# Named table sets, the pooled mean from the pieces of x, three bits of the sedenion transform as sign products

## The chip, the cores and the metric

The kernel runs on one core of one Trainium2 chip. The metric is the device time of one launch in microseconds, the median of several runs; the profile is one further execution.

## What is computed

Eight images x of 192 channels and 48 x 48 positions pass through four layers. Cut to what matters here:

```python
# layer 0: selective scan over the 2304 positions, then an instance norm
xin, z = split(einsum(x_hwc, in_proj_w))
u = silu(depthwise_conv3x3(xin) + conv_b)
dt, Bp, Cp = split(u @ x_proj_w.T)
delta = softplus(dt @ dt_proj_w.T + dt_proj_b)
h_t = exp(delta_t * A) * h_(t-1) + delta_t * u_t * B_t          # 384 channels x 16 states
y_t = sum_s h_t * C_t + u_t * D
fused = fuse(out_proj(layernorm(y) * silu(z)))
x1 = x + (fused - mean(fused)) / sqrt(var(fused) + eps)
# layer 1: a masked depthwise convolution, its taps from the pooled mean
t = relu(bn(mean(x1) @ w1.T));  taps = t @ w2.T + b2             # 4 taps a channel survive the mask
x2 = conv3x3(x1, taps * MASK) + bias
# layer 2: mixing in frequency, then an MLP
x3 = x2 + ifft2(fc2(gelu(fc1(fft2(layernorm(x2))))))
x4 = x3 + mlp2(gelu(mlp1(layernorm(x3))))
# layer 3: windows of 4 x 4 positions, multiplied as sedenions of 16 parts, then an MLP
xw = get_window(layernorm(x4)) @ sedenion_full_weight(w_sed)
x5 = x4 + (gelu(reverse_window(xw)) @ proj_w + proj_b)
out = x5 + fc2(gelu(fc1(layernorm(x5))))
```

## The kernel before

**The pipeline.** Layers 1 to 3 of one image run beside layer 0 of the next. Layer 0 is cut into six pieces of eight rows (384 positions), so an image has six stages, S0 to S5; each is one block with a barrier at its end (`together`). `opening` fills the pipeline in eight blocks, `image` is called by a hardware loop for images 0 to 5 and then for 6 (no image after next) and 7 (layers 1 to 3 alone). `later_slice` says what a stage holds of layers 1 to 3:

- S0: `pooled_taps` (L936), `masked_convolution`, `rows_dft`, `columns` and the first of the frequency steps (`frequencies`, L1445 its gelu); between them `layer_norm` runs as norm_1
- S1: frequency steps; S2: the rest of them, `rows_inverse`, norm_2 and half of the MLP
- S3: the rest of the MLP, norm_3, `forward_transform`, `transformed_products`; S4: `corrections`, `project`; S5: norm_4 and the last MLP.

**Beside them, for each piece:** the scan (L673 makes the decays on ACT, L712, L737 and L717 are its step on DVE, two states each, and PE sums the states in L775; for a number of steps DVE adds the two states first, L722, so that PE has one product for two), `finish` of the piece scanned before (its layer norm, L851 to L861, and the gates), and `prepare` of the next (short convolution on DVE in L622 and L625, or a third of it on PE in L556; softplus in L602 to L608).

**The order of the work.** Each part is one generator for each engine that yields due times; `spread` and `bent` scale them, and the instructions of an engine are issued in the order of their due times. The tables behind that are `SHARES` (what part of a stage each unit of the later layers gets), `LAG` (how much later DVE is due), `BEND`, `SIDE` (finish, prepare), `ADDED` (scan steps that DVE adds in a stage), `INSTANCE` and `CONV_ON_PE` (stages whose short convolution is a third on PE). Every engine works through its own queue in order; a wait at its head holds what stands behind it.

**ACT's tables.** Before, the compiler puts a table load ahead of each activation whose function the loaded set lacks. Ln and Exp are taken from different sets, so each reciprocal square root (Ln in L851, L1151; Exp in L853, L1153) and each softplus (L606, L608) has a load between them.

**The pooled mean.** `pooled_taps` loads x into `xres`, DVE adds it to the normalised `fused` (L956, two halves), ACT copies each half and accumulates its mean (L973), PE multiplies by w1 and DVE makes t (L962 to L964); PE multiplies by w2 (L999), DVE adds the bias (L967), ACT builds eight diagonal matrices (L979), and the masked convolution's products (L1040) use them.

**norm_3 and the transform.** norm_3 takes statistics of every token (L1077, L1125 to L1132), ACT makes the deviation (L1151, L1153), DVE normalises 24 tiles (L1141), PE transposes them to channels (L1185, 48 a norm) and ACT evicts them by windows into `cw` (L1161, 24). `forward_transform` is a transform of sums and differences over the sixteen parts, four bits one after the other, each of four operations on DVE (L1553): the products (L1626) need all four. Behind the products stands the inverse transform, sixteen operations of the same line.

## Time and profile before

| what | value |
|---|---|
| median of 3 runs | 8749.03 us (8735.13 to 8753.6) |
| the profiled execution | 8732.88 us, span 8731.1 us |
| PE busy | 6947.3 us (80%) |
| DVE busy | 6740.0 us (77%) |
| ACT busy | 4539.4 us (52%) |
| POOL busy | 1063.7 us (12%) |
| mean granted clock of PE | 0.869 |

The times named here are of one execution, in microseconds from the span's start. Busy shares are means over stages with different limits; a stage is read from its own windows. The stages of one turn of the loop begin at 5013.2 (S0), 5206.1, 5363.6, 5529.6, 5709.7 and 5869.7 (S5), and the next turn at 6048.1. PE is the engine of matmuls, PEld its weight loads, DVE the vector engine, ACT the scalar engine.

### The profile page before, as it was taken

The numbers are of one execution on the slowest core, as the hardware profiler recorded it, in microseconds if no ns is written. First come the engines' busy times: TensorE is split into PE (matmuls) and PEld (weight loads), VectorE is DVE, ScalarE is ACT, GpSimd is POOL, SyncE is SP. The second block draws the span as 40 slices with busy tenths as digits, with TensorE's granted clock in tenths as the row PEclk, the third lists the DMA queues.
The fourth block names the chain that finished last, engine by engine and source line by source line (L and its number), as shares of the span: only waits on it lengthen the run. The fifth ranks groups of instructions, "written<-read, shape, count | busy, mean of one in ns | idle before, by whom it ended". The sixth has DMA issues, their size and how long they took to land. (4 is left out here: it accounts for less than half of the span.)

```text
span 8731.1 us, 83167 instructions
## 1 busy us (share of the span) xinstructions
PE 6947.3 (80%) x29716; PEld 4229.0 (48%) x29716; DVE 6740.0 (77%) x10055; ACT 4539.4 (52%) x7040; POOL 1063.7 (12%) x1262
## 2 busy tenths in 40 slices
PE   5777778887779788797787877888877988878779
PEld 3333325653357424663256532565335742466258
DVE  6999779877897868978699777987789786893041
ACT  2455565456545565455753656545654557533421
POOL 1111111111111111111111011111111111110000
PEclk7888889888889889898898988888888988988889
DMA  2222222222221212222122222212222121221110
GB/s 75 75 68 81 62 56 65 54 69 58 55 71 51 72 50 59 71 58 68 49 55 69 66 65 56 65 54 69 58 55 71 51 74 47 63 68 40 33 31 17
DMA packets 195309, 517.67 MB, mean 59 GB/s; under 512 B 16142, under 2 KB 75196, under 8 KB 189212
## 3 DMA queue, kind: packets, MB, share of 16 engines
q1 hardware_dynamic: 194876, 512.11, 21.3%
q8 instruction: 247, 4.05, 0.2%
q14 instruction: 186, 1.52, 0.1%
HBM read 434.20 MB, written 77.86 MB: 59 GB/s over the span
## 5 line engine op out<-in xcount | busy, mean ns | idle before, releaser
L737 DVE TENSOR_TENSOR_SCAN scan_work<-decay,state,scan_work 128x384 f32<-128x384 f32 x2304 | 2210.6, 1000 | 2.4
L775 PE MATMUL psum<-scan_work,ident 128*128 128x384 f32 x3378 | 1536.5, 569 | 534.5 <-DVE scan_work L722 320.9
L767 POOL COPY state<-scan_work 128x2 f32<-128x2 f32 x1152 | 1035.2, 899 | 6609.7 <-DVE scan_work L737 6609.7
L712 DVE TENSOR_TENSOR scan_work<-delta_u,b_and_c 128x768 f32<-128x768 f32 x1152 | 1090.9, 947 | 486.0 <-PE psum L775 311.2
L673 ACT ACTIVATE decay<-delta,A 128x384 f32<-128x384 f32 x2304 | 1206.1, 602 | 344.3 <-DVE scan_work L737 213.3
L775 PEld LDWEIGHTS psum<-scan_work,ident 128*128 128x128 f32 x3378 | 666.6, 215 | 1173.6 <-DVE scan_work L722 410.5
L717 DVE TENSOR_TENSOR scan_work<-scan_work,b_and_c 128x768 f32<-128x768 f32 x1152 | 1100.2, 955 | 38.7 <-POOL state L767 2.0
L1677 PE MATMUL psum<-arena 96*96 96x144 f32 x6016 | 793.1, 291 | 136.3 <-PEq L231 136.3
L1677 PEld LDWEIGHTS psum<-arena 96*96 96x96 f32 x6016 | 774.4, 167 | 204.6 <-issue 182.0
L1445 ACT ACTIVATE arena<-psum,fc1b 128x1104 f32<-128x1104 f32 (+1 forms) x400 | 472.6, 1181 | 349.9 <-PE psum L1412 348.8
L1412 PE MATMUL psum<-arena,fc_tiles 32*128 32x368 f32 (+1 forms) x2400 | 437.5, 618 | 266.8 <-ACT arena L1445 227.6
L625 DVE SCALAR_TENSOR_TENSOR u<-conv_in,conv_w,u 128x384 f32<-128x384 f32 x936 | 538.5, 606 | 0.1
L1261 DVE TENSOR_TENSOR arena<-psum,arena 96x192 f32<-96x192 f32 x384 | 133.1, 347 | 415.9 <-PE psum L1233 415.5
L1220 PE MATMUL psum<-arena,m 96*128 96x384 f32 x1152 | 402.8, 502 | 26.6 <-ACT arena L1251 15.7
L1220 PE MATMUL psum<-arena,f 96*128 96x384 f32 x1152 | 412.9, 508 | 4.6 <-ACT arena L1168 4.6
L1428 PE MATMUL psum<-arena,fc_tiles 128*32 128x368 f32 (+1 forms) x2400 | 395.2, 575 | 20.9 <-ACT arena L1445 20.9
L1412 PEld LDWEIGHTS psum<-arena,fc_tiles 32*128 32x128 f32 x2400 | 147.9, 216 | 544.5 <-ACT arena L1445 412.5
L1233 PE MATMUL psum<-m,arena 128*96 128x192 f32 x2304 | 399.0, 328 | 13.8 <-DVE arena L1261 13.8
L1233 PEld LDWEIGHTS psum<-m,arena 128*96 128x96 f32 x2304 | 373.4, 164 | 58.8 <-issue 46.6
L1233 PE MATMUL psum<-f,arena 128*96 128x192 f32 x2304 | 392.4, 327 | 0.0
L1233 PEld LDWEIGHTS psum<-f,arena 128*96 128x96 f32 x2304 | 375.2, 164 | 31.0 <-issue 19.6
L1553 DVE TENSOR_TENSOR arena<-arena 96x1152 f32<-96x1152 f32 x256 | 332.3, 1349 | 19.5 <-ACT arena L1634 18.2
(171 smaller groups left out, 9301.1 us busy)
## 6 DMA issues: line engine op xcount, KB each, us to landing
b_and_c<-bc_scratch SPq DMA_DIRECT2D x384, 768.0 KB, 5.1
arena<-w_hat_scratch SPq DMA_DIRECT2D x8, 2304.0 KB, 13.4
arena<-w_minus_scratch SPq DMA_DIRECT2D x40, 432.0 KB, 4.1
fused_scratch<-gates SPq DMA_DIRECT2D x48, 288.0 KB, 2.9
arena<-fused_scratch SPq DMA_DIRECT2D x8, 1728.0 KB, 10.0
arena<-in_x SPq DMA_DIRECT2D x8, 1728.0 KB, 14.1
spec_in_scratch<-arena SPq DMA_DIRECT2D x48, 288.0 KB, 3.8
arena<-spec_out_scratch SPq DMA_DIRECT2D x16, 864.0 KB, 10.0
```

What stands on the lines that cost most here:

```text
L625: nc.vector.scalar_tensor_tensor(acc, src, wt, acc, ALU.mult, ALU.add).then_inc(conv, 1)
L673: nc.scalar.activation(k.a[:, n % DEEP, sub, :], of.delta[:, m, :], ACT.Exp, scale=k.A[:, at:at + 1]).then_inc(sem, 1)
L712: nc.vector.tensor_tensor(k.hw[:, n % 3, :, :], piece.du[:, m, :].unsqueeze(1).to_broadcast([128, 2, TT]), k.bc[:, p % 2, 0, :, :], ALU.mu ...
L717: nc.vector.tensor_tensor(k.hw[:, n % 3, :, :], k.hw[:, n % 3, :, :], k.bc[:, (n // ND) % 2, 1, :, :], ALU.mult).then_inc(product if n in ...
L737: nc.vector.tensor_tensor_scan(k.hw[:, n % 3, sub, :], k.a[:, n % DEEP, sub, :], k.hw[:, n % 3, sub, :], k.state[:, at:at + 1], ALU.mult, ...
L767: nc.gpsimd.tensor_copy(k.state[:, m * NS + 2 * p:m * NS + 2 * p + 2], k.hw[:, n % 3, :, TT - 1]).then_inc(kept, 1)
L775: last = nc.tensor.matmul(piece.acc[m][:, 0:TT], k.t["ident"][:], k.hw[:, n % 3, sub, :], start=p == 0 and sub == 0, stop=p == NS // 2 - 1 ...
L1220: last = nc.tensor.matmul(k.P[:, n % 2, 0:Q], t[w1][:, kc, m * 128:m * 128 + 128], src[:, kc, 4 * (begin + j):4 * (begin + j) + 4, :].rear ...
L1233: last = nc.tensor.matmul(k.P[0:96, 2 + n % 2, 0:C], k.hid[:, j % 2, m, w * 96:w * 96 + 96], t[w2][:, m, :], start=m == 0, stop=m == NF - 1)
L1412: last = nc.tensor.matmul(k.P[:, t, 0:cols], k.W1[32 * t:32 * t + 32, at:at + 128], k.spec[32 * t:32 * t + 32, c0:c0 + cols], start=True, ...
L1445: nc.scalar.activation(k.fh[:, n % 2, :, 0:cols], k.P[:, 0:TILES, 0:cols], ACT.Gelu, bias=k.t["fc1b"][:, 0:1]).then_inc(gel, 1)
L1677: last = nc.tensor.matmul(k.P[0:96, n % 4, q * NW:q * NW + NW], k.wsed[:, kc, i ^ kk, mo * 96:mo * 96 + 96], k.cw[:, kc, i, :], start=m == ...
```

## The change

- **Named table sets.** `tables(name)` loads a set by name when another is loaded: one set that holds both Ln and Exp, and those of SiLU, GELU and Sqrt. Counted in the order of an image's six stages, there were 14, 26, 20, 18, 10 and 26 loads and are 8, 23, 15, 10, 7 and 22.
- **Pooled mean from the pieces.** `finish` makes on ACT the mean of the piece of x that it still holds (two copies of 96 x 384 with an accumulator), `instance_norm` sums these and adds the mean of the normalised `fused`, by four small operations on DVE. `pooled_taps` no longer copies x1: its small products start with the stage, the two x1 adds stand behind the taps on DVE, and x comes in two transfers, behind that of w2.
- **Three bits as sign products.** norm_3 issues for each pair of tokens' tiles, beside the four transposes to `cw`, eight products with a matrix of signs (`walsh`) into a second bank, and ACT evicts both, 48 pieces instead of 24. `forward_transform` keeps one bit, four operations on DVE instead of sixteen. `cw` stays the untransformed windows, which `corrections` needs.
- **New positions.** `SHARES`, `LAG`, `BEND`, `SIDE`; `ADDED` is 14 for S0 (19) and 24 for S3 (16); no stage has its short convolution on PE, where S0 had.
- Two semaphores of each layer norm become one.

```diff
+    def tables(self, name):
+        if self.loaded_tables != name:
+            self.nc.scalar.preload_act_table_set(name)
+            self.loaded_tables = name
...
@@ finish, scalar
+        yield .6
+        for kc in range(2):
+            part = piece.x[:, kc, 0:TT]
+            nc.scalar.activation(part, part, ACT.Copy, scale=1.0 / L, accum_out=k.x_sums[:, kc, j:j + 1]).then_inc(x_mean, 1)
@@ instance_norm, vector
+        dve.wait_ge(ended.x_mean, 2)
+        c.inc(nc.vector.tensor_reduce(k.pool[:], k.x_sums[:], AXX, ALU.add))
+        link(nc.vector.tensor_tensor(k.mv[:, 1, 0:2], k.mv[:, 0, 0:4:2], k.rs[:, 0:2], ALU.mult))
+        dve.wait_ge(rstd, 1)
+        link(nc.vector.tensor_tensor(k.mv[:, 1, 0:2], k.mv[:, 1, 0:2], shift, ALU.add))
+        c.inc(nc.vector.tensor_tensor(k.pool[:], k.pool[:], k.mv[:, 1, 0:2], ALU.add))
@@ pooled_taps
-        sp.dma_start(k.xres, k.d["x"][b].rearrange("(a p) n -> p a n", p=96)).then_inc(loaded, 16)
         sp.dma_start(k.w2, k.d["w2"]).then_inc(w2_in, 16)
+        for mo in range(2):
+            sp.dma_start(k.xres[:, mo, :], k.d["x"][b].rearrange("(a p) n -> p a n", p=96)[:, mo, :]).then_inc(x_in[mo], 16)
...
-        for mo in range(2):
-            yield .2 + .2 * mo
-            act.wait_ge(x1, mo + 1)
-            nc.scalar.activation(fused[:, mo, :].rearrange("p (r c) -> p r c", c=W), k.x1p[:, mo, 1:H + 1, 1:W + 1],
-                                 ACT.Copy, scale=1.0 / L, accum_out=k.pool[:, mo:mo + 1]).then_inc(pooled, 1)
+        yield .3
         dve.wait_ge(w_mm, 1)
         nc.vector.tensor_tensor(k.wts[:], k.P[0:96, 1, 0:8], t["b2"][:].rearrange("p a n -> p (a n)"), ALU.add).then_inc(taps, 1)
+        for mo in range(2):
+            yield .6 + .4 * mo
+            dve.wait_ge(x_in[mo], 16)
+            nc.vector.tensor_tensor(k.x1p[:, mo, 1:H + 1, 1:W + 1], fused[:, mo, :].rearrange("p (r c) -> p r c", c=W),
+                                    k.xres[:, mo, :].rearrange("p (r c) -> p r c", c=W), ALU.add).then_inc(x1, 1)
@@ layer_norm, scalar
         yield 0
+        k.tables(EXP_LN)
         act.wait_ge(merge, 6)
...
@@ layer_norm, tensor
             last.then_inc(tr, 1)
+            if windows is not None:
+                for kc in range(2):
+                    for odd in range(2):
+                        at = kc * C + odd * 96
+                        for w in range(2):
+                            last = nc.tensor.matmul(k.P[0:96, (2 * n + 1) % 4, at:at + 96], dst[:, 2 * n + w, kc * 96:kc * 96 + 96],
+                                                    k.t["walsh"][:, w * odd, :], start=w == 0, stop=w == 1)
+                last.then_inc(tr, 1)
@@ forward_transform, vector
-        yield from transform(dve, nc.vector, path, HALVES, done, 0, 1)
+        for m, at in enumerate(HALVES):
+            yield .5 * m
+            butterflies(nc.vector, k.wa, k.yw, BITS[1], at, done)
...
-ADDED = (19, 11, 11, 16, 24, 8)
+ADDED = (14, 11, 11, 24, 24, 8)
-CONV_ON_PE = (0,)
+CONV_ON_PE = ()
```

**Where it moves instructions.** DVE in S0, at t (`t_vec`) and the tap weights; the other names are the scan's. Before, the two adds of x1 (L956) stand ahead of these rows, with three scan steps between the second add and the tap weights:

```order
L717 TENSOR_TENSOR scan_work<-scan_work,b_and_c 128x768
L962 TENSOR_SCALAR t_vec<-psum,bn 48x1
L963 TENSOR_SCALAR t_vec<-t_vec,bn_rstd,bn 48x1
L964 TENSOR_SCALAR t_vec<-t_vec 48x1
L737 SCALAR_TENSOR_TENSOR scan_work<-decay,state,scan_work 128x384 x2
L722 TENSOR_TENSOR scan_work<-scan_work 128x384
L712 TENSOR_TENSOR scan_work<-delta_u,b_and_c 128x768
L967 TENSOR_TENSOR tap_weights<-psum,b 96x8
```

With the change, the same engine and place, and on to the first of the adds:

```order
L988 TENSOR_SCALAR t_vec<-t_vec,bn_rstd,bn 48x1
L989 TENSOR_SCALAR t_vec<-t_vec 48x1
L754 SCALAR_TENSOR_TENSOR scan_work<-decay,state,scan_work 128x384 x2
L729 TENSOR_TENSOR scan_work<-delta_u,b_and_c 128x768
L734 TENSOR_TENSOR scan_work<-scan_work,b_and_c 128x768
L992 TENSOR_TENSOR tap_weights<-psum,b 96x8
L754 SCALAR_TENSOR_TENSOR scan_work<-decay,state,scan_work 128x384 x2
L739 TENSOR_TENSOR scan_work<-scan_work 128x384
L729 TENSOR_TENSOR scan_work<-delta_u,b_and_c 128x768
L734 TENSOR_TENSOR scan_work<-scan_work,b_and_c 128x768
L754 SCALAR_TENSOR_TENSOR scan_work<-decay,state,scan_work 128x384 x2
L996 TENSOR_TENSOR arena<-arena 96x48x48
```

The tap weights now come ahead of both adds; the first stands two scan steps behind them, the second a step further on.

DVE in S3, from the last normalisation (96x192) to the front butterflies (the operations on `arena` of 96 x 1152 elements), between them the scan and the short convolution (`u`). Before:

```order
L1141 TENSOR_SCALAR arena<-arena,mean_var,rstd_tok 96x192 x6
L737 SCALAR_TENSOR_TENSOR scan_work<-decay,state,scan_work 128x384 x2
L722 TENSOR_TENSOR scan_work<-scan_work 128x384
L712 TENSOR_TENSOR scan_work<-delta_u,b_and_c 128x768
L1553 TENSOR_TENSOR arena<-arena 96x8x144 x2
L622 TENSOR_SCALAR u<-conv_in,conv_w,vec 128x384 x2
L1553 TENSOR_TENSOR arena<-arena 96x8x144 x2
L717 TENSOR_TENSOR scan_work<-scan_work,b_and_c 128x768
L622 TENSOR_SCALAR u<-conv_in,conv_w,vec 128x384
L1553 TENSOR_TENSOR arena<-arena 96x4x288 x2
```

With the change:

```order
L1165 TENSOR_SCALAR arena<-arena,mean_var,rstd_tok 96x192 x12
L739 TENSOR_TENSOR scan_work<-scan_work 128x384
L729 TENSOR_TENSOR scan_work<-delta_u,b_and_c 128x768
L734 TENSOR_TENSOR scan_work<-scan_work,b_and_c 128x768
L754 SCALAR_TENSOR_TENSOR scan_work<-decay,state,scan_work 128x384 x2
L637 TENSOR_SCALAR u<-conv_in,conv_w,vec 128x384
L1591 TENSOR_TENSOR arena<-arena 96x4x288 x2
L637 TENSOR_SCALAR u<-conv_in,conv_w,vec 128x384 x2
```

Before, a scan and its addition stand between the last normalisation and the first of sixteen butterflies; now a whole scan step and more of the short convolution stand ahead of the first of four.

PE in S3, at the transposes of norm_3 (`ident`), with the scan's products and `x_piece` of the next piece between. Before:

```order
L775 MATMUL psum<-scan_work,ident 128x384 x2
L1185 MATMUL psum<-ident,arena 96x96 x4
L823 MATMUL psum<-scan_y,w_out_fuse 96x384 x3
L1185 MATMUL psum<-ident,arena 96x96 x32
L775 MATMUL psum<-scan_work,ident 128x384
L1185 MATMUL psum<-ident,arena 96x96 x12
L542 MATMUL psum<-x_piece,w_in 128x336 x4
```

With the change, the first part of the same stretch:

```order
L840 MATMUL psum<-scan_y,w_out_fuse 96x384 x3
L1213 MATMUL psum<-ident,arena 96x96 x4
L1221 MATMUL psum<-walsh,arena 96x96 x8
L792 MATMUL psum<-scan_work,ident 128x384
L1213 MATMUL psum<-ident,arena 96x96 x4
L1221 MATMUL psum<-walsh,arena 96x96 x8
L1213 MATMUL psum<-ident,arena 96x96 x4
L1221 MATMUL psum<-walsh,arena 96x96 x8
```

The transposes that stood together are now each followed by eight sign products, twelve times.

## Rows read from the trace of the kernel before

**Rows 1.** Windows of the loop's fifth turn, S0 to S3: columns as in the first row.

```profile
core 0: us, PE busy (x) PEld busy (x) DVE busy (x) ACT busy (x) POOL busy (x), PEclk, DMA share, GB/s
5013.20:5206.10 192.90, 146.97 (x500) 67.27 (x501) 139.44 (x213) 107.27 (x172) 23.97 (x28) 0.84 0.24 65
5206.10:5363.60 157.50, 126.63 (x534) 45.65 (x534) 115.49 (x148) 117.58 (x150) 20.69 (x25) 0.84 0.16 47
5363.60:5529.60 166.00, 132.53 (x498) 76.78 (x499) 146.30 (x243) 91.00 (x138) 18.30 (x25) 0.88 0.24 62
5529.60:5709.70 180.10, 121.26 (x516) 82.64 (x516) 171.94 (x240) 85.79 (x150) 33.49 (x26) 0.83 0.26 75
```

**Rows 2.** Windows, the masked convolution in S0.

```profile
5058.80:5103.50 44.70, 43.99 (x162) 22.62 (x161) 25.29 (x48) 21.66 (x35) 2.90 (x6) 0.99 0.07 25
```

**Rows 3.** Windows, the quarter of S0 ahead of the column transforms.

```profile
5105.70:5151.80 46.10, 34.43 (x80) 16.64 (x80) 45.60 (x77) 19.09 (x40) 8.06 (x6) 0.81 0.46 114
```

**Rows 4.** Windows, S3 during norm_3 and during the butterflies.

```profile
5613.20:5629.70 16.50, 11.87 (x67) 6.78 (x65) 16.21 (x42) 9.30 (x30) 1.39 (x5) 1.00 0.32 98
5629.70:5661.00 31.30, 7.52 (x19) 4.06 (x20) 31.30 (x35) 3.93 (x9) 6.64 (x2) 0.61 0.48 120
```

**Rows 5.** Timeline of S3: start, us, engine, line, tiles [idle before <-releaser].

```profile
5619.53 0.83 PE L1185 MATMUL psum<-ident,arena 96*96 96x96 f32 x8
...
5623.14 1.83 DVE L1141 TENSOR_SCALAR arena<-arena,mean_var,rstd_tok 96x192 f32<-96x192 f32 x6
...
5624.43 1.71 ACT L1161 ACTIVATE arena<-psum 96x192 f32<-96x192 f32 x6 [1.19 <-PE psum L1185]
...
5659.85 4.38 PE L1626 MATMUL psum<-arena 96*96 96x144 f32 x18 [19.42 <-DVE arena L1553]
```

**Rows 6.** Timeline of S0, from the second x1 add to the first product.

```profile
5038.14 2.53 DVE L956 TENSOR_TENSOR arena<-arena 96x2304 f32<-96x2304 f32 x1
...
5042.96 1.92 DVE L737 TENSOR_TENSOR_SCAN scan_work<-decay,state,scan_work 128x384 f32<-128x384 f32 x2
...
5046.68 1.92 DVE L737 TENSOR_TENSOR_SCAN scan_work<-decay,state,scan_work 128x384 f32<-128x384 f32 x2
...
5054.71 0.16 DVE L967 TENSOR_TENSOR tap_weights<-psum,b 96x8 f32<-96x8 f32 x1
...
5058.76 3.42 PE L1040 MATMUL psum<-arena 96*96 96x384 f32 x8
```

**Rows 7.** Groups by line: busy us, mean ns | idle before <-releasers.

```profile
L1553 DVE TENSOR_TENSOR arena<-arena 96x1152 f32<-96x1152 f32 x256 | 332.3, 1349 | 19.5 <-ACT arena L1634 18.2 <-ACT arena L1161 1.3
...
L722 DVE TENSOR_TENSOR scan_work<-scan_work 128x384 f32<-128x384 f32 x615 | 332.5, 541 | 2.0 <-issue 0.5
...
L625 DVE SCALAR_TENSOR_TENSOR u<-conv_in,conv_w,u 128x384 f32<-128x384 f32 x936 | 538.5, 606 | 0.1
...
L1185 PE MATMUL psum<-ident,arena 96*96 96x96 f32 x1152 | 163.3, 290 | 174.3 <-DVE arena L1141 170.6
...
L1052 ACT ACTIVATE arena<-psum 96x384 f32<-96x384 f32 x96 | 43.9, 493 | 14.1 <-PE psum L1027 14.1
...
L973 ACT ACTIVATION_READ_ACCUMULATOR arena<-arena 96x1 f32 x16 | 3.0, 186 | 0.0
```

**Rows 8.** Timeline of S0: norm_1's deviation, and the short convolution's end.

```profile
5105.70 0.31 ACT L1151 ACTIVATE rstd_tok<-rstd_tok,eps 96x24 f32<-96x24 f32 x1 [0.90 <-DVE rstd_tok L1132]
...
5106.03 1.28 ACT L1153 ACT_TABLE_LOAD   x1
...
5107.33 0.22 ACT L1153 ACTIVATE rstd_tok<-rstd_tok 96x24 f32<-96x24 f32 x1
...
5150.66 1.14 DVE L625 SCALAR_TENSOR_TENSOR u<-conv_in,conv_w,u 128x384 f32<-128x384 f32 x2
...
5156.09 0.93 ACT L593 ACTIVATE u<-u 128x384 f32<-128x384 f32 x2
```

**Rows 9.** Timeline of image 7's S0: x lands, first product of the masked convolution.

```profile
8051.97 5.02 DVE L956 TENSOR_TENSOR arena<-arena 96x2304 f32<-96x2304 f32 x2 [15.54 <-DMA arena<-in_x]
...
8065.94 4.60 PE L1040 MATMUL psum<-arena 96*96 96x384 f32 x7 [2.61 <-ACT arena L979]
```

More of the change, by code:

```diff
@@ L784, in finish @@
     nc, v = k.nc, k.t["vec384"]
-    (mean_mm, cent, sq, var_mm, root, rstd, z_mm, z_done, norm, affine, gate, out_mm, out, stored) = k.sems(14)
-    piece.out_mm, piece.out, piece.stored = out_mm, out, stored
+    (mean_mm, cent, sq, var_mm, rstd, z_mm, z_done, norm, affine, gate, out_mm, out, stored, x_mean) = k.sems(14)
+    piece.out_mm, piece.out, piece.stored, piece.x_mean = out_mm, out, stored, x_mean
     j, y, sz, fo, rs = piece.j, k.y, k.sz, k.fo, k.y_rstd
     MEAN, VAR, Z, OUT = 0, 1, 2, 2 + ND
-    emptied = [(cent, ND), (root, 1)] + [(z_done, m + 1) for m in range(ND)] + [(out, 1), (out, 2)]
+    emptied = [(cent, ND), (rstd, 1)] + [(z_done, m + 1) for m in range(ND)] + [(out, 1), (out, 2)]
     def bank(use):
@@ L936, in pooled_taps @@
     nc, t = k.nc, k.t
-    loaded, x1, pooled, t_mm, tvec, w_mm, taps, border, own, w2_in, diagonals = k.sems(11)
+    x_first, x_second, x1, t_mm, tvec, w_mm, taps, border, own, w2_in, diagonals = k.sems(11)
     ready["border"], ready["summed_x"], ready["diagonals"] = (border, 3), (x1, 2), (diagonals, 8)
-    fused = k.fin
+    fused, x_in = k.fin, (x_first, x_second)
     def sync(sp):
         yield 0
-        sp.dma_start(k.xres, k.d["x"][b].rearrange("(a p) n -> p a n", p=96)).then_inc(loaded, 16)
         sp.dma_start(k.w2, k.d["w2"]).then_inc(w2_in, 16)
+        for mo in range(2):
+            sp.dma_start(k.xres[:, mo, :], k.d["x"][b].rearrange("(a p) n -> p a n", p=96)[:, mo, :]).then_inc(x_in[mo], 16)
     def vector(dve):
@@ L950, in link @@
             dve.wait_ge(own, c.inc(ins))
[L952 to L959 removed]
+        yield .1
         dve.wait_ge(t_mm, 1)
@@ L988, in tensor @@
     def tensor(pe):
-        yield .55
-        pe.wait_ge(pooled, 2)
+        yield 0
         for kc in range(2):
@@ L1103, in layer_norm @@
     if to_channels:
-        ready["channels"] = (copied, half * (1 if windows is None else 2))
+        ready["channels"] = (copied, half * (1 if windows is None else 4))
     if store is not None:
@@ L1149, in scalar @@
         yield 0
+        k.tables(EXP_LN)
         act.wait_ge(merge, 6)
-        nc.scalar.activation(k.rs[:], k.rs[:], ACT.Ln, bias=k.eps[0:96, :], scale=1.0 / C).then_inc(root, 1)
-        act.wait_ge(root, 1)
-        nc.scalar.activation(k.rs[:], k.rs[:], ACT.Exp, scale=-.5).then_inc(rinv, 1)
+        nc.scalar.activation(k.rs[:], k.rs[:], ACT.Ln, bias=k.eps[0:96, :], scale=1.0 / C).then_inc(rstd, 1)
+        act.wait_ge(rstd, 1)
+        nc.scalar.activation(k.rs[:], k.rs[:], ACT.Exp, scale=-.5).then_inc(rstd, 1)
         if windows is not None:
@@ L1156, in scalar @@
                 yield .26 + .05 * n
[L1157 removed]
                 bw, iw = divmod(2 * n, WIN)
[L1159 to L1163 removed]
+                for h, held in enumerate((windows, k.wa)):
+                    act.wait_ge(tr, 2 * n + h + 1)
+                    for kc in range(2):
+                        to = held[:, kc, :, :].rearrange("p (r w) (b t) -> p w r b t", w=WIN, b=WH // WIN)
+                        nc.scalar.activation(to[:, iw:iw + 2, :, bw, :],
+                                             k.P[0:96, (2 * n + h) % 4, kc * C:kc * C + C].rearrange("p (w t r) -> p w r t", w=2, r=WIN),
+                                             ACT.Copy).then_inc(copied, 1)
         if transposed is not None:
@@ L1179, in tensor @@
             pe.wait_ge(norm, 2 * n + 2)
-            if n >= 4:
-                pe.wait_ge(copied, (n - 3) * (1 if windows is None else 2))
+            if windows is None and n >= 4:
+                pe.wait_ge(copied, n - 3)
+            if windows is not None and n >= 2:
+                pe.wait_ge(copied, 4 * (n - 1))
             for kc in range(2):
@@ L1184, in tensor @@
                     at = kc * C + w * 96
-                    last = nc.tensor.transpose(k.P[0:96, n % 4, at:at + 96], dst[:, 2 * n + w, kc * 96:kc * 96 + 96],
-                                               k.t["ident"][0:96, 0:96])
+                    last = nc.tensor.transpose(k.P[0:96, (n if windows is None else 2 * n) % 4, at:at + 96],
+                                               dst[:, 2 * n + w, kc * 96:kc * 96 + 96], k.t["ident"][0:96, 0:96])
             last.then_inc(tr, 1)
+            if windows is not None:
+                for kc in range(2):
+                    for odd in range(2):
[4 more added lines that the diff above has]
+                last.then_inc(tr, 1)
     programs = dict(scalar=scalar, vector=vector)
@@ L1580, in forward_transform @@
     before = dict(ready)
-    ready["transformed"], ready["weights"] = (done, 16), (loaded, 16)
-    path = [k.cw, k.wa, k.yw, k.wa, k.yw]
+    ready["transformed"], ready["weights"] = (done, 4), (loaded, 16)
     def vector(dve):
         after(dve, before, "channels")
-        yield from transform(dve, nc.vector, path, HALVES, done, 0, 1)
+        for m, at in enumerate(HALVES):
+            yield .5 * m
+            butterflies(nc.vector, k.wa, k.yw, BITS[1], at, done)
     def sync(sp):
```

72 lines of the change are left out of this document (39 added, 33 removed).

## The prediction

> **What bounds the kernel now.** I read the windows by stage first. In the stages of one image [rows 1] no engine is busy throughout: DVE is the nearest to it in S3 (171.94 of 180.10 us), PE in S0 (146.97 of 192.90), and in S1 PE and ACT have 126.63 and 117.58 of 157.50. So each stage has its own limit, and a microsecond taken from an engine counts only where that engine is waited for. Cutting S0 further shows its limit change hands. In the masked convolution [rows 2] PE is busy for 43.99 of 44.70 us at a granted clock of 0.99, with DVE at 25.29; in the 46.10 us behind it, ahead of the column transforms [rows 3], DVE is busy for 45.60. In S3 [rows 4] DVE is busy for all 31.30 us in which it does the butterflies, and PE for 7.52 of them; the sedenion products start only then, after PE waited 19.42 us for the last butterfly [rows 5].
>
> The sum is made against the profiled execution, 8732.88 us; the median of the three runs is 8749.03, 16.15 us (0.18%) above it, and I add that at the end.
>
> **S0: masked convolution earlier.** Before, it began when both x1 adds, two pooling copies, two small products and the eight diagonals had followed one another: second add 5038.14 + 2.53, tap weights at 5054.71, first product at 5058.76, 45.6 us into the stage [rows 6]. Now the pooled mean is ready with the stage, the taps come on DVE well ahead of the adds, and the adds are last. The order on DVE has, up to the tap weights before, both adds and eight scan steps; up to the second add now, the same adds and seven steps. A step takes 3.72 us, the distance of two scans' starts [rows 6]. The diagonals (2.2 us on ACT) and PE's queue, 4.0 us between tap weights and first product, are off the chain too. So the convolution starts 3.7 + 4.0 = 7.7 us earlier, near 38 us. x arrives in two transfers behind that of the taps' weights; DVE comes to the adds some 7 us later than before, so I cost the extra issue at nothing; unhidden it is a few us at the start of an image.
>
> It stays PE's for its 44.7 us. But nine operations of the short convolution go to DVE, at most 9 x 606 ns = 5.5 us [rows 7], and five additions leave it, 5 x 541 ns = 2.7 us. These nine stand in the stretch of 46.10 us that DVE already filled [rows 3], with one scan step more: 5.5 + 3.7 - 2.7 = 6.5 us longer there. DVE's last part of u ended at 5150.66 + 1.14 = 5151.80, ACT took it at 5156.09 [rows 8]: 4.3 us of slack. Of the 7.7 us DVE loses 6.5 and has those 4.3 in hand, so 7.7 - 6.5 + 4.3 = 5.5 at most reaches the frequency steps; one table load ahead of the softplus's second half gives 1.3 and ACT's wait for u in its queue takes some of it. I take **-5** (bounds: -9, all of the 7.7 and one load; +3, the 6.5 with neither gain nor slack).
>
> **Table loads.** The order has 114 for an image before and 85 now; one takes 1.28 us [rows 8]. Total 232 x 1.28 = 298 us of ACT, but ACT is waited for only in places: S1 loses 3 of them (3.85 us) in the chain of PE and ACT through the gelu and gets two mean copies, each 0.49 and a reading of 0.19 [rows 7], 1.36 us: **-2.5** (0 to -3.85). In S2 DVE is the busiest (146.30 of 166.00) and five loads shorten only two chains from Ln to Exp: **-1** (+1 to -3). S4 **-0.7**, S5 **-0.8** (the four small operations before the next image's step cost about one load), image 6's S5 -2.5, the opening -4 (three loads on the chain).
>
> What the Exp pays for a load is seen at one place [rows 8]: Ln ends at 5106.01, the load runs from 5106.03 for 1.28 us and the Exp starts at 5107.33. The Trainium skill (ScalarE: Activation LUTs, What ACT_TABLE_LOAD costs) adds a drain of some 1.38 us to each switch, 2.66 us in all. By that, the five loads per image that I count on chains would give an estimated 7 x 5 x 1.38 = 48 us more. The row agrees with the load alone.
>
> **S3: butterflies out.** Twelve of the sixteen in front of the products go: 12 x 1349 ns = 16.2 us of DVE [rows 7]. Eight more additions come, 8 x 541 ns = 4.3 us. Net -11.9 on the engine that fills the stage. In their place norm_3 issues 96 products beside its 48 transposes, and ACT evicts 48 pieces, not 24. From the rows of its transposes and evictions [rows 5]: eight in 0.83 us, 104 ns each, so 144 in 15.0 us; six evictions in 1.71 us, 48 in 13.7 us. They overlap, since PE has two banks ahead. DVE, from the moment that the deviation is there, has 24 normalisations (six in 1.83 us, 7.3) and by its order two scan steps and two additions (2 x 3.72 + 2 x 0.54 = 8.5) before the first butterfly: about 16 us. PE's queue in that stretch also holds some products of the scan and the next piece, so it ends at 17 to 19 us: DVE waits for 1 to 3, I take 2.4. The first products start some 15 us earlier in the stage; they are not what ends it. **-9.5** (bounds: -12, no wait; +16, each of the 144 at its mean of 290 ns, below).
>
> **The tail (image 7, nothing beside it).** The masked convolution began at 8065.94, 14.0 us after x had landed at 8051.97 [rows 9]. Now only the add of the half that lands last, 2.5 us, and half a microsecond for the product to start stand between: **-11**, and a load, -1.3. In its S3 the twelve butterflies (-16.2) are on the chain, but the added products hide behind nothing: between 104 and 290 ns each, +1 to +28, I take +12: **-4**. One load each in two stages more, after rounding: together **-18**.
>
> **Sum.** Per image -5 - 2.5 - 1 - 9.5 - 0.7 = -18.7; seven images -130.9; six times -0.8 = -4.8; -2.5; -4; -18: **-160.2**. 8732.88 - 160.2 = 8572.7; with the 16.15 us to the median, **8589**.
>
> **Rivals.**
>
> 1. *norm_3 becomes the bound (slower).* If weight load and product of each small matmul follow one another, the 144 take their mean of 290 ns [rows 7], 41.8 us, and DVE, there at 16, waits 26 us: S3 is 14 us longer than before instead of 9.5 shorter, 7 x 23.6 = 165, and image 7's S3, where the butterflies pay for less, +14 instead of -4, 18. 8589 + 183 = **8772**, 0.26% slower. It decides from some 264 ns for an instruction. For it: the mean of 290, in a group whose instructions often wait for the normalisation in between. Against: eight in 0.83 us, with the clock at 1.00 in that stretch [rows 4]. The Trainium skill (TensorE: Matmul & The Clock Gate, The mechanism) speaks for it: a weight load overlaps with running matmuls only if the row group differs, and here all use the same rows. The row of eight in 0.83 us bears that out at most in part. 0.08.
> 2. *The gain of S3 eaten.* Products and evictions take turns, 12 times 1.2 + 1.2 us, about 29 us: DVE waits 13, S3 is 1 us longer than before, 7 x 10.5 = 74, and some 10 more at the end: **8673**. For it: ACT takes each pair only when it is done, and two banks are a short queue. 0.14.
> 3. *S0's gain given back.* u on DVE becomes the last thing before the frequency steps; ACT stands at its wait, with the gelu's work queued behind it, and S1 only shifts: 7 x (5 + 2.5) = 52: **8641**. For it: DVE's 45.60 of 46.10 us. 0.13.
> 4. *More comes off.* All of S0's 9, S1's 3.85, S2's 3, S3's 11.9 and 2 in S4: 29.8 an image, 208 in seven; with 2.5 in S5 (15) and the ends as above some 245: **8504**. It needs ACT to be waited for more often than I see, also if a load costs its neighbours more than its own time. 0.13.
>
> That the change doesn't do what it says is settled by the order: loads, butterflies and adds are where they are said to be.
>
> **The numbers.** My forecast 0.52, the rivals 0.08, 0.14, 0.13, 0.13. What a measurement of this kernel tells from no change is about 0.2%, 17.5 us. Slower: rival 1, whose price would have to be nearly full: 0.05, same 0.03; all others are faster by more, 0.92. The range goes from 8480, somewhat below rival 4, to 8690, above rivals 2 and 3; rival 1 is left out, and part of the tails of the others.
>
> **What would show it.** In the profile after: S0 with the masked convolution's first product at 37 to 40 us and the stage 4 to 7 us shorter; the load counts with some 644 in all; S3 near 170 us with DVE at 160, the wait ahead of the first butterfly under 3 us, the products a third of the time earlier; image 7's first stage 10 to 13 us shorter, its S3 by 4. Wrong if DVE waits over 10 us for norm_3's evictions, if the frequency steps begin at the same time as before, or if a stage without an edit of its own (S2, S4, S5) changes by over 4 us.

## The result, and the profile after

The changed kernel takes 8696.72 us (median of 5 runs, 8666.59 to 8699.3) against 8749.03: a ratio of 0.9936, 95% interval 0.9918 to 0.9954, so 52 us faster where 160 were forecast. The profiled executions are 36 us apart, 8732.88 and 8696.92, and the stages below are theirs: mean lengths over the seven images (six for S5).

| stage | before | after | forecast | measured |
|---|---|---|---|---|
| opening (8 blocks) | 863.7 | 855.6 | -4 | -8.1 |
| S0 | 193.9 | 201.3 | -5 | **+7.4** |
| S1 | 158.4 | 153.8 | -2.5 | -4.6 |
| S2 | 163.1 | 162.4 | -1 | -0.7 |
| S3 | 179.5 | 178.7 | -9.5 | **-0.8** |
| S4 | 159.4 | 155.9 | -0.7 | -3.5 |
| S5 | 178.0 | 176.5 | -0.8 | -1.5 |
| image 7, S0 | 142.9 | 132.4 | -12.3 | -10.5 |
| image 7, S3 | 118.5 | 125.7 | -4 | **+7.2** |

Four windows of the kernel after, S0 to S3 of the same turn of the loop, columns as in [rows 1]:

```profile
4975.10:5178.90 203.80, 154.65 (x492) 69.09 (x492) 141.68 (x216) 96.76 (x165) 29.22 (x28) 0.78 0.24 62
5179.00:5333.70 154.70, 126.64 (x534) 45.06 (x534) 115.52 (x148) 114.68 (x151) 19.16 (x25) 0.85 0.17 48
5333.70:5496.20 162.50, 129.84 (x498) 76.67 (x499) 145.57 (x243) 85.78 (x137) 22.62 (x25) 0.87 0.23 63
5496.20:5674.90 178.70, 133.64 (x692) 97.25 (x692) 159.98 (x236) 82.84 (x170) 26.00 (x26) 0.86 0.29 76
```

In S3 DVE is busy for 159.98 us where it was for 171.94: the 12.0 us of work are gone, as worked out, and the stage is 1.4 us shorter only. 10.6 us of them are now idle time. In S0 DVE has 2.2 us more and the granted clock is 0.78, not 0.84.

Most of DVE's idle time in S3 is in one row. The timeline of the kernel after, around norm_3, with PE, ACT and DVE (columns as in [rows 5]):

```profile
5589.06 0.49 PE L1213 MATMUL psum<-ident,arena 96*96 96x96 f32 x4
5589.39 1.52 PE L1221 MATMUL psum<-walsh,arena 96*96 96x96 f32 x16
5590.75 0.49 PE L1213 MATMUL psum<-ident,arena 96*96 96x96 f32 x4
...
5590.95 0.98 ACT L1187 ACTIVATE arena<-psum 96x192 f32<-96x192 f32 x4 [0.71 <-PE psum L1221]
...
5590.68 0.95 DVE L729 TENSOR_TENSOR scan_work<-delta_u,b_and_c 128x768 f32<-128x768 f32 x1
5605.25 0.96 DVE L734 TENSOR_TENSOR scan_work<-scan_work,b_and_c 128x768 f32<-128x768 f32 x1 [13.62 <-issue]
...
5608.34 2.61 DVE L1591 TENSOR_TENSOR arena<-arena 96x1152 f32<-96x1152 f32 x2
```

The order shows eight sign products a pair of tiles; the trace shows sixteen. An f32 product is issued as two passes, a transpose as one. From one pair's first transpose (5589.06) to the next's (5590.75) it is 1.69 us, 0.33 for four transposes and 1.36 for eight products: 170 ns a product, not the 104 ns that I took from the transposes. ACT, with four evictions in 0.98 us, waits 0.7 us for each pair, so PE is the one that sets the pace; it is busy for 25.25 of the 27.20 us of norm_3:

```profile
5578.00:5605.20 27.20, 25.25 (x251) 23.57 (x252) 13.59 (x34) 12.87 (x50) 0.45 (x2) 0.94 0.26 82
5605.20:5625.00 19.80, 6.59 (x17) 3.53 (x17) 19.75 (x27) 3.93 (x8) 4.92 (x2) 0.65 0.66 159
```

Against [rows 4], norm_3's stretch is 10.7 us longer and the one behind it 11.5 shorter. DVE's row with 13.62 us of idle time ends when the last eviction does: the wait for all the channels does not stand ahead of the first butterfly (5608.34), but at the end of norm_3's own work, ahead of a scan step that does not need it. The program text shows that too: in `forward_transform` the wait stands ahead of the first due time.

The groups by line of the kernel after, as in [rows 7]:

```profile
L1213 PE MATMUL psum<-ident,arena 96*96 96x96 f32 x1152 | 159.7, 284 | 130.9 <-DVE arena L1165 129.8
L1221 PE MATMUL psum<-walsh,arena 96*96 96x96 f32 x1536 | 152.9, 255 | 0.0
...
L198 ACT ACT_TABLE_LOAD x645 | 827.5, 1283 | 96.7 <-PEq L241 57.7 <-issue 16.4 <-SPq L189 10.8
```

1536 passes are 8 images x 96 products x 2. The loads are 645, where some 644 were forecast (876 before).

In S0 the convolution starts as early as was forecast, and that is lost again. Times from the start of the stage, in the turn of [rows 1], before, after and in the first two experiments:

| S0, us from its start | before | after | conv. on PE | S0's old positions |
|---|---|---|---|---|
| masked convolution's first product | 45.6 | 38.0 | 37.9 | 49.5 |
| last eviction of the row transform | 120.5 | 119.7 | 119.6 | 126.4 |
| u's last operation on DVE ends | 138.6 | 141.1 | 134.9 | 143.9 |
| first gelu of the frequency steps | 149.4 | 155.7 | 149.5 | 154.7 |
| from there to the last of S0's gelus | 35.6 | 40.0 | 40.1 | 33.9 |

### The profile page after: what moved, and what is told of

It reads as the page before. It is cut to its first block and busy times, and to the rows that moved or that the text cites. A ratio compares the mean times of both kernels' runs of the same rounds, so it can differ in the third digit from the quotient of the medians.

```text
span 8695.1 us, 86088 instructions
## 1 busy us (share of the span) xinstructions
PE 7043.3 (81%) x31084; PEld 4341.4 (50%) x31084; DVE 6655.7 (77%) x10075; ACT 4312.2 (50%) x7161; POOL 1106.6 (13%) x1262
## 5 line engine op out<-in xcount | busy, mean ns | idle before, releaser
L784 POOL COPY state<-scan_work 128x2 f32<-128x2 f32 x1152 | 1077.6, 935 | 6558.1 <-DVE scan_work L754 6558.1
L792 PEld LDWEIGHTS psum<-scan_work,ident 128*128 128x128 f32 x3336 | 648.1, 214 | 1277.1 <-DVE scan_work L739 532.6
L640 DVE SCALAR_TENSOR_TENSOR u<-conv_in,conv_w,u 128x384 f32<-128x384 f32 x992 | 569.2, 605 | 0.1
L1256 PE MATMUL psum<-arena,m 96*128 96x384 f32 x1152 | 406.5, 502 | 36.9 <-PEq L241 16.2
L1269 PEld LDWEIGHTS psum<-m,arena 128*96 128x96 f32 x2304 | 381.9, 167 | 53.4 <-issue 37.9
L1269 PEld LDWEIGHTS psum<-f,arena 128*96 128x96 f32 x2304 | 373.9, 163 | 28.3 <-issue 18.2
## 6 DMA issues: line engine op xcount, KB each, us to landing
arena<-w_hat_scratch SPq DMA_DIRECT2D x8, 2304.0 KB, 13.5
```

Source lines behind the costliest of these rows:

```text
L640: nc.vector.scalar_tensor_tensor(acc, src, wt, acc, ALU.mult, ALU.add).then_inc(conv, 1)
L784: nc.gpsimd.tensor_copy(k.state[:, m * NS + 2 * p:m * NS + 2 * p + 2], k.hw[:, n % 3, :, TT - 1]).then_inc(kept, 1)
L792: last = nc.tensor.matmul(piece.acc[m][:, 0:TT], k.t["ident"][:], k.hw[:, n % 3, sub, :], start=p == 0 and sub == 0, stop=p == NS // 2 - 1 ...
L1256: last = nc.tensor.matmul(k.P[:, n % 2, 0:Q], t[w1][:, kc, m * 128:m * 128 + 128], src[:, kc, 4 * (begin + j):4 * (begin + j) + 4, :].rear ...
L1269: last = nc.tensor.matmul(k.P[0:96, 2 + n % 2, 0:C], k.hid[:, j % 2, m, w * 96:w * 96 + 96], t[w2][:, m, :], start=m == 0, stop=m == NF - 1)
```

## The experiments

Each was timed beside the kernel before on its own chip; ratios are against that. Lengths of stages are those of its profile, as in the table above.

**1. A third of S0's short convolution back on PE.**

```diff
-CONV_ON_PE = ()
+CONV_ON_PE = (0,)
```

> The change, with a third of S0's short convolution on PE again (nothing else undone). Theory A (the nine operations on DVE make u late and hold the frequency steps): S0, 201.3 us on average with the change, falls by 5 to 9 us to 192 to 196, and the run by 35 to 60 us, to about 8640 to 8660. Rival B (S0's other positions, the shares, the lag and the fewer additions, make it longer): S0 stays at 200 to 203 and the run within 15 us of 8697. Rival C (PE's lower granted clock in the frequency steps, 0.74 against 0.85, is the loss): S0 falls only if the clock there rises to 0.8 or more, whatever DVE does.

Measured: 8629.0 us, ratio 0.9878 [0.9845, 0.991]; S0 195.7, S1 151.8. Theory A holds: u is ready 6.2 us earlier, the first gelu comes at 149.5, and S0 is 5.6 us shorter. The clock in the frequency steps stays at 0.70, so C is not what this edit repaired. This version is 0.6% faster than the change, the intervals just apart.

**2. All positions of S0 as before.**

```diff
-SHARES = ((6.3, 19.1, 19.6, 30.5, 10, 24.6, 1.7),
+SHARES = ((10.7, 19.2, 15, 24, 10, 24.6, 0),
...
-LAG = (0.028,
+LAG = (0.034,
-SIDE = ((0.8, 45, 41.4, 8.8),
+SIDE = ((0, 45, 41.4, 6.5),
-ADDED = (14,
+ADDED = (19,
-CONV_ON_PE = ()
+CONV_ON_PE = (0,)
```

> The change, with all positions of S0 as before (shares, lag, side, 19 additions, a third of the convolution on PE); table sets, pooled mean and S1 to S5 stay as changed. Theories A and B: S0 falls to 187 to 193, below the 193.9 of before, since the earlier pooled mean and the fewer loads remain; the run at about 8600 to 8640. Against both (the pooled mean's new order of work is itself what makes S0 longer): S0 stays above 197.

Measured: 8646.74 us, 0.9895 [0.9862, 0.9927]; S0 195.6, between what the two sides expected. The new pooled mean does not make the convolution early by itself (49.5 us; with the old shares DVE comes to the adds later), and brings S0 nothing against 193.9. What this run has instead is a faster stretch of gelus. The same 146 instructions of PE in that stretch, windows of the kernel before in two of its turns, then of this run and of the one ahead of it:

```profile
4121.40:4161.90 40.50, 34.10 (x146) 9.93 (x146) 13.45 (x17) 24.32 (x25) 0.86 (x2) 0.66 0.06 20
5162.60:5198.20 35.60, 26.61 (x146) 7.89 (x146) 13.45 (x17) 23.99 (x25) 0.87 (x2) 0.86 0.08 23
```

```profile
5104.90:5138.80 33.90, 26.26 (x146) 7.71 (x146) 13.38 (x17) 22.67 (x24) 0.87 (x2) 0.90 0.07 24
```

```profile
5083.00:5123.10 40.10, 33.96 (x146) 9.71 (x146) 12.09 (x15) 22.82 (x24) 1.42 (x2) 0.70 0.06 20
```

At a granted clock of 0.86 to 0.90, mostly the level of 2.4 GHz, the stretch takes 34 to 36 us; at 0.66 to 0.70, where much of it is at 1.2 GHz, 40. Before, three of seven images had the longer one; after, all seven had 37 to 40 (39.1 on average, 37.6 before). Of S0's 7.4 us, 1.5 are this and 5.7 the later first gelu (154.1 on average, 148.4 before).

**3. The sign products as 4 of 192 columns in place of 8 of 96.**

```diff
-for odd in range(2):
-    at = kc * C + odd * 96
-    for w in range(2):
-        last = nc.tensor.matmul(k.P[0:96, (2 * n + 1) % 4, at:at + 96], dst[...], k.t["walsh"][:, w * odd, :], ...)
+for w in range(2):
+    last = nc.tensor.matmul(k.P[0:96, (2 * n + 1) % 4, kc * C:kc * C + C], dst[...],
+                            k.t["walsh"][:, w:w + 2, :].rearrange("p a n -> p (a n)"), ...)
```

> The change, with the sign products as 4 of 192 columns in place of 8 of 96 for each pair of tiles (half the weight loads, the same columns). Theory D (PE's stretch in norm_3, 24.5 us, is set by the sign products' number, each issued twice, and DVE waits 13.6 us for it): the stretch shrinks to 14 to 18 us, DVE's wait to 3 to 8, S3 from 178.7 to 170 to 174, image 7's S3 from 125.7 to 116 to 120, the run to about 8640. Rival E (columns streamed, not instructions, are what PE pays): the stretch stays at 23 to 25 us and S3 within 1 us. Rival F (ACT's 48 evictions set it): the stretch stays above 20 us, ACT busy in it without gaps.

Measured: 8681.38 us, 0.9928 [0.9906, 0.9951]; S3 177.2, image 7's 125.7. Rival E: half the instructions take the same time.

```profile
5582.07 0.49 PE L1213 MATMUL psum<-ident,arena 96*96 96x96 f32 x4
5582.40 1.47 PE L1219 MATMUL psum<-walsh,arena 96*96 96x192 f32 x8
5583.71 0.49 PE L1213 MATMUL psum<-ident,arena 96*96 96x96 f32 x4
...
5596.12 0.96 DVE L734 TENSOR_TENSOR scan_work<-scan_work,b_and_c 128x768 f32<-128x768 f32 x1 [12.89 <-issue]
```

A pair takes 1.64 us, not 1.69, and DVE waits 12.89. What PE pays is columns times passes, 0.85 to 0.89 ns each: 0.86 in a transpose's pass (four in 0.33 us), 0.89 in a pass of 96 columns (sixteen in 1.36), 0.85 in one of 192 (eight in 1.31). Eight weight loads fewer save 0.05 us. The rule of the Trainium skill that I held against the change (TensorE: Matmul & The Clock Gate, The mechanism), taken by the row group alone, that a weight load overlaps with running matmuls only where that differs, would make half the loads a visible saving; the trace shows 0.05 us a pair.

**4. DVE's wait right ahead of the butterflies, norm_3 spread wider.**

```diff
-after(dve, before, "channels")
 for m, at in enumerate(HALVES):
-    yield .5 * m
+    yield .3
+    if m == 0:
+        after(dve, before, "channels")
...
-          (1.1, 48.3, 10.6, 7.7, 40.3, 0.9),
+          (1.1, 48.3, 17, 8, 33.6, 0.9),
```

> The change, with DVE's wait for the channels moved from behind the last normalisation to right ahead of the first butterfly, norm_3 spread over a larger share of S3 (17 for 10.6) and the four butterflies in one piece. Theory D (DVE stands idle only because the wait stands ahead of work that does not need it): DVE's idle time there falls from 13.6 to under 5 us, S3 to 168 to 174, the run to about 8635 to 8660. Rival G (the scan's own products, behind norm_3's in PE's queue, hold DVE as well): the idle time moves to the scan's steps and S3 stays at 177 to 180.

Measured: 8706.9 us, 0.996 [0.9945, 0.9975], thus no faster than the change (the intervals overlap); S3 is 182.8. Theory D as put for this run fails. The idle time left the butterflies, but stands in three pieces at the short convolution, whose input is now behind norm_3's products in PE's queue:

```profile
5600.13 0.48 DVE L637 TENSOR_SCALAR u<-conv_in,conv_w,vec 128x384 f32<-128x384 f32 x1 [2.49 <-ACT conv_in L595]
...
5605.96 0.48 DVE L637 TENSOR_SCALAR u<-conv_in,conv_w,vec 128x384 f32<-128x384 f32 x1 [3.62 <-ACT conv_in L595]
...
5612.12 0.48 DVE L637 TENSOR_SCALAR u<-conv_in,conv_w,vec 128x384 f32<-128x384 f32 x1 [5.67 <-ACT conv_in L595]
```

**5. Without the sign products (base: run 1).** The sixteen butterflies, 24 evictions and S3's positions of before.

```diff
-ready["transformed"], ready["weights"] = (done, 4), (loaded, 16)
+ready["transformed"], ready["weights"] = (done, 16), (loaded, 16)
...
+yield from transform(dve, nc.vector, path, HALVES, done, 0, 1)
...
-ADDED = (14, 11, 11, 24, 24, 8)
+ADDED = (14, 11, 11, 16, 24, 8)
```

> The run with the convolution on PE in S0 (8629 us), with the transform of before: sixteen butterflies on DVE, 24 evictions, no sign products, and S3's shares, lag, bend, side and additions of before. Theory D (the sign products on PE, at twice the price of a transpose, eat what DVE saves): S3 goes from 177.4 to 175 to 179, thus no difference, and image 7's S3 from 127.3 down to 116 to 119; the run within 25 us of 8629, rather below it. Rival H (the sign products do save DVE most of the 9.5 us that was forecast): S3 becomes 184 to 188 and the run 45 to 75 us slower.

Measured: 8637.57 us, 0.9882 [0.9866, 0.9899]; S3 179.3, image 7's 118.1. Theory D: with or without sign products it is the same time. They win 1.9 us in S3 and lose 9.2 at the end.

**6. The table sets alone, on the kernel before.** Only `tables` and its 14 calls.

> The kernel before with the named table sets alone. If the loads count as forecast (some 5 of them per image on a chain, 1.28 us each): S1 from 158.4 to about 155.5, S2, S4 and S5 each 0.5 to 2 us shorter, S0 by 1 to 2, the run 45 to 75 us faster than before. Rival I (the loads were hidden; what S1 and S4 gained comes from other edits): within 20 us of before. Rival J (a load costs its neighbours more than its 1.28 us): over 100 us faster.

Measured: 8655.93 us, 0.9901 [0.9884, 0.9917], a larger gain than the whole change, the intervals just apart. S1 is 152.8, S5 176.3, the opening 853.6; S0 193.6 and S3 180.1 nearly as before. S2, which was to be shorter, is 164.5, 1.4 longer. Its profiled execution, 8681.79, is 26 us above the median, so of some 87 us its stages show 51. Between the two sizes expected: three loads fewer are 5.6 us in S1, where I had 3.85 for them.

**7. and 8. DVE's other work brought ahead of the wait (base: run 1).** The short convolution in S3 starts earlier, the wait stands ahead of the butterflies; 8 has the wide products of run 3 too, and its butterflies are due later still.

```diff
-        (6.9, 44.5, 50.8, 0),
+        (4, 36, 62, 0),
...
-          (1.1, 48.3, 10.6, 7.7, 40.3, 0.9),
+          (1.1, 48.3, 10.6, 11, 37, 0.9),
```

> The run with the convolution on PE in S0 (8629 us), with the short convolution's input in S3 brought forward ahead of norm_3 (side 4, 36, 62 for 6.9, 44.5, 50.8), and DVE's wait for the channels behind some 10 us of scan and convolution, right ahead of the four butterflies. Theory D with G (DVE stood still in the stretch of norm_3 because its other work was behind PE's and ACT's queues): the idle time at the butterflies falls from 13.6 to 3 to 6 us, S3 from 177.4 to 166 to 171, the run 40 to 75 us below 8629. Rival K (S3 is held by the chain through the MLP, norm_3, products and the last butterflies, not by DVE's sum of work): S3 stays within 3 us of 177.

> As the one before, with the sign products as 4 of 192 columns and some 4 us more of DVE's other work ahead of the wait. If work ahead of the wait was still short, S3 is 2 to 4 us below that run; if the products then come too late, the idle time moves to the butterflies behind the products and S3 is the same or 1 to 3 us longer.

Measured: 8712.82 (0.9967 [0.9951, 0.9982]) and 8722.87 us (0.9981 [0.9971, 0.9991]); S3 189.0 and 189.4. Both expectations fail. DVE's wait at the butterflies does go to 1.94 us, but the work in front delays the MLP, where DVE now waits for PE, and the last butterflies wait for the products:

```profile
5546.56 0.35 DVE L1298 TENSOR_TENSOR arena<-psum,arena 96x192 f32<-96x192 f32 x1 [9.27 <-PE psum L1269]
...
5613.99 5.16 DVE L1591 TENSOR_TENSOR arena<-arena 96x1152 f32<-96x1152 f32 x4 [1.94 <-ACT arena L1187]
...
5651.36 1.35 DVE L1591 TENSOR_TENSOR arena<-arena 96x1152 f32<-96x1152 f32 x1 [6.72 <-ACT arena L1674]
```

**9. Neither sign products nor S0's positions:** run 5 with the edit of run 2, so that of the change the table sets, the pooled mean and the positions of S1, S2, S4, S5 are left.

> The change without the sign products (transform and S3's positions of before) and with S0's positions of before: what is left of it is the table sets, the pooled mean from the pieces and the positions of S1, S2, S4 and S5. Against the run with the table sets alone (8656 us) it shows the pooled mean. If the earlier taps are worth what was forecast, S0 is 3 to 6 us below 193.6 and the run below 8620. If the convolution's earlier start is given back on DVE and on PE ahead of the frequency steps, S0 stays at 193 to 197, image 7's first stage falls from 141.6 to about 132 all the same, and the run is within 25 us of 8650.

Measured: 8640.32 us, 0.9893 [0.9868, 0.9918]; S0 196.5, image 7's first stage 131.9. The pooled mean is worth 10 us once, at the end, and nothing in the loop, where S0 is 2.9 us longer than with the table sets alone. S4 is 156.2 here and 159.0 with the table sets alone, so its 3 us come from the positions or the mean, which were not tried apart.

**10. As run 4, on run 1, with the short convolution later.** `SIDE` of S3 is (6.9, 55, 40.3, 0).

> The run with the convolution on PE in S0 (8629 us), with norm_3 over a larger share of S3 (17 for 10.6), DVE's wait for the channels right ahead of the four butterflies, and the short convolution's part of S3 begun later (side 6.9, 55, 40.3 for 6.9, 44.5, 50.8), so that only scan steps stand ahead of the wait. If DVE's idle time at norm_3 is what S3's length pays (theory D): the idle time goes to 2 to 5 us and S3 from 177.4 to 168 to 172. If the chain through MLP, norm_3, butterflies and products sets S3 (rival K): S3 is 177 to 184, with DVE idle behind the products instead.

Measured: 8663.61 us, 0.9916 [0.9892, 0.994]; S3 181.7. The idle time is again elsewhere: 7.19 us at a scan step, for PE's sum of states behind norm_3's products, 1.96 at the butterflies, 6.47 behind the products. The products are late because of a transfer that no theory here had named, that of their weights (`w_hat`, 2304 KB):

```profile
5603.36 1.01 PE L1666 MATMUL psum<-arena 96*96 96x144 f32 x3 [6.19 <-DMA arena<-w_hat_scratch]
```

It is issued when the channels are ready, and lands some 13 us later.

**11. The four butterflies in one piece (base: run 1).** `yield 0` for `yield .5 * m` in `forward_transform`.

> The run with the convolution on PE in S0 (8629 us), with all four front butterflies in one piece behind the wait, so that the products can start some 7 us earlier; DVE's sum of work and its wait of 13.6 us stay. Rival K (the chain sets S3): S3 is 4 to 8 us shorter. Theory D (DVE's sum of work and its idle time set S3): S3 stays within 2 us of 177.4.

Measured: 8626.13 us, 0.9878 [0.9855, 0.9901]; S3 178.3. It does not show what an earlier start of the products is worth, for they start no earlier. The butterflies end 8.3 us behind the channels, where they ended at 12.8 in run 1, but in both runs the first product comes 18.2 us behind the issue of its weights' transfer: the weights land at some 13.5 us, and ahead of the products in PE's queue stands a sum of the scan's states that waits for DVE.

```profile
5553.82 0.32 SPq L1630 DMA_DIRECT2D arena<-w_hat_scratch  x1
...
5556.91 5.15 DVE L1591 TENSOR_TENSOR arena<-arena 96x1152 f32<-96x1152 f32 x4
...
5570.57 1.65 PE L792 MATMUL psum<-scan_work,ident 128*128 128x384 f32 x2 [5.56 <-DVE scan_work L739]
5572.02 1.40 PE L1665 MATMUL psum<-arena 96*96 96x144 f32 x5
```

**12. A third of S3's convolution on PE, without sign products (base: run 5).** `CONV_ON_PE = (0, 3)`.

> The run without the sign products and with the convolution on PE in S0 (8638 us), with a third of S3's short convolution on PE too. With sixteen butterflies in front DVE is busy for some 172 of S3's 179 us, PE for some 122: if DVE's sum of work sets S3, the nine operations (5.5 us) that leave it shorten S3 to 173 to 176, and the run to about 8600 to 8620. If S3 is set by the chain through MLP, norm_3, butterflies and products, S3 stays at 178 to 180 and the run at 8638.

Measured: 8636.52 us, 0.9881 [0.986, 0.9901]; S3 180.4. In one turn DVE's work is 167.28 us, where it was 171.75 in run 5, and the stage no shorter: so without the sign products S3 is not set by DVE's sum of work alone.

**13. and 14. Half of the sign products (base: run 1);** the transform's third bit is left out with them. 14 has run 11's edit too.

```diff
-for w in range(2):
-    last = nc.tensor.matmul(..., dst[:, 2 * n + w, ...], k.t["walsh"][:, w * odd, :], start=w == 0, stop=w == 1)
+last = nc.tensor.matmul(..., dst[:, 2 * n + odd, ...], k.t["walsh"][:, 0, :], start=True, stop=True)
```

> The run with the convolution on PE in S0 (8629 us), with half of the sign products: of each pair of tiles every output takes only one tile's product, so the transform's third bit is left out and the output of layer 3 is not the reference's; evictions, butterflies and positions stay. Theory D, cost side (PE's 24.5 us in norm_3, made long by 96 sign products at two passes, hold DVE for 13.6 us): the stretch falls to 15 to 18 us, DVE's wait to 4 to 7 us, S3 from 177.4 to 168 to 172, image 7's S3 from 127.3 to 117 to 120. Rival K (another chain sets S3): the wait falls as well, but S3 stays at 175 to 179 and other waits of DVE grow.

> As the one before, with the four butterflies in one piece behind the wait (again without the third bit). If the products' start limits S3 once the stretch of norm_3 is short, S3 is 3 us or more below that run; if DVE's sum of work does, within 2 us of it.

Measured, in two runs each: 8571.09 us, 0.9801 [0.9757, 0.9845], and 8571.87, 0.9802 [0.9758, 0.9846]. S3 is 170.8 and 170.3, image 7's S3 118.4 and 118.9, and DVE's wait of 13.6 us is

```profile
5524.56 0.96 DVE L734 TENSOR_TENSOR scan_work<-scan_work,b_and_c 128x768 f32<-128x768 f32 x1 [7.69 <-issue]
```

With nothing changed but the number of products on PE, the wait falls by 5.9 us, S3 by 6.6 and image 7's S3 by 8.9. That is the price of theory D. The channels, and with them the first product, come 6.6 us earlier than in run 1 on average, so the run does not tell DVE's wait from the products' start. What makes up the 7.69 us that are left was not taken apart; in the trace a pair takes 1.01 us on PE, and ACT's evictions are then as full (14 in 3.57 us). In 14 the first product comes 18.2 us behind the channels as in 13, so it too leaves open what an earlier start is worth.

## Why the prediction was wrong

**The step that failed in S3 is the price of a sign product.** I priced "144 in 15.0 us" from the transposes' row at 104 ns; a product of f32 goes through PE in two passes, 170 ns. The kernel before has it: L1626's 64 products of an image in the order are 128 in the trace, L1185's 144 transposes are 144. So PE's part of norm_3 took 24.5 us (5579.95 to 5604.42), not 17 to 19, and DVE waited 13.6 us, not 2.4. That is 11 us more waiting, against the 8.7 us that S3 missed. In the same step I put the wait ahead of the first butterfly, with 8.5 us of scan before it; it stands some 3 us earlier. Run 13 shows the cause by its price, run 3 that it is columns and passes, not instructions or weight loads. The first sedenion product came 3 us earlier in the stage (127.2 us from its start, 130.3 before), not 15. In rival 2 the size (13 us of waiting) is the measured one, but its mechanism, products and evictions in turn, is not: ACT waits for PE at each pair.

**Image 7's S3**, +7.2 for -4, missed in both of its terms. The added products, put at +12, make the channels ready 73.2 us into the stage where it was 59.3, 13.9 later with one load less: DVE is done with the normalisations in 7 us and waits 16.5. And the twelve butterflies, put at -16.2, were not on the chain in full. The products' weights, whose transfer is issued when the channels are ready, land some 13 us later; before, that was under 20.4 us of butterflies, now it is behind 5.2. Before:

```profile
8435.07 0.30 SPq L1591 DMA_DIRECT2D arena<-w_hat_scratch  x1
8435.11 20.39 DVE L1553 TENSOR_TENSOR arena<-arena 96x1152 f32<-96x1152 f32 x16 [1.30 <-ACT arena L1161]
8455.55 17.76 PE L1626 MATMUL psum<-arena 96*96 96x144 f32 x128 [21.15 <-DVE arena L1553]
```

With the change:

```profile
8405.57 0.30 SPq L1630 DMA_DIRECT2D arena<-w_hat_scratch  x1
8405.61 5.16 DVE L1591 TENSOR_TENSOR arena<-arena 96x1152 f32<-96x1152 f32 x4 [16.49 <-ACT arena L1187]
8418.61 18.48 PE L1665 MATMUL psum<-arena 96*96 96x144 f32 x128 [13.71 <-DMA arena<-w_hat_scratch]
```

From the channels to the first product it is 13.0 us instead of 20.5, a gain of 7.4; 13.9 - 7.4 and 0.7 more for the products make the stage's 7.2.

**The step that failed in S0 is the sum 7.7 - 6.5 + 4.3.** Its first term is right (38.0 for 45.6), and DVE's extra work nearly: from the convolution's last product to u's last operation it is 60.5 us where it was 53.3, 7.2 more for 6.5. But the masked convolution itself, which I held at its length, takes 42.6 us where it took 39.7, with products of the gates (L831, 1.45 us) in its midst and at a granted clock of 0.95 for 0.99. Windows from its first product to its last, before and after:

```profile
5058.80:5098.50 39.70, 39.70 (x139) 19.89 (x138) 22.02 (x39) 18.71 (x29) 2.90 (x6) 0.99 0.06 20
```

```profile
5013.10:5055.70 42.60, 42.59 (x142) 21.34 (x143) 24.21 (x42) 20.31 (x35) 2.58 (x4) 0.95 0.06 19
```

So 7.6 - 2.9 - 7.2 leaves u 2.5 us later, and the row transform ends 0.8 us earlier only. The 4.3 us of slack that I set against the rest was none, since ACT's order puts u behind column evictions that came later too: the column transforms stand in PE's queue behind a sum of the scan's states that waits for DVE.

```profile
5113.82 1.65 PE L792 MATMUL psum<-scan_work,ident 128*128 128x384 f32 x2 [7.00 <-DVE scan_work L739]
...
5116.73 0.47 ACT L1424 ACTIVATE arena<-psum 96x368 f32<-96x368 f32 x1 [7.67 <-PE psum L1418]
...
5122.59 0.94 ACT L607 ACTIVATE u<-u 128x384 f32<-128x384 f32 x2
```

The window of the kernel after, from the convolution's end to the columns:

```profile
5061.50:5106.00 44.50, 28.16 (x61) 12.59 (x62) 42.92 (x78) 14.81 (x32) 8.32 (x7) 0.73 0.40 103
```

DVE is about as full as in [rows 3], 42.92 of 44.50 us, where it was 45.60 of 46.10. u came 2.5 us later, its activation 4.6, the first gelu 6.3. Rival 3 named u on DVE as the last thing and stopped at zero. Run 1 shows it: undone, S0 falls by 5.6. The frequency steps' clock, which I had not priced, has the remaining 1.5.

**Mis-sized, with the right sign:** the loads. S1 got 4.6 (with run 6 alone 5.6) for 2.5, the opening 8.1 for 4; three loads on a chain of PE and ACT turned out at more than 1.28 us each, and why was not tried. The Trainium skill's figure with the drain (ScalarE: Activation LUTs, What ACT_TABLE_LOAD costs), 2.66 us a switch, lies above the 1.9 us a load of S1 in run 6; the row with 1.28 lies below.

**As forecast or near it:** the count of loads, DVE's work in S3, the masked convolution's start, and image 7's first stage (-10.5 for -12.3; the second half of x landed 0.8 us after DVE was free for it).

What stays open: why without the sign products (runs 5 and 12) S3 does not follow DVE's work; whether the price of the sign products reaches S3 by DVE's wait or by the products' start, which run 13 moves together; and what decides at which clock a turn's gelus run.
